# PSUM banks in four pairs: one instruction of VectorE, ScalarE or GpSimd takes two banks, and the low part of x is split on GpSimd

### What does this kernel compute?

```python
x = shift_tokens(x)
q, k, v = jnp.split(x @ Wqkv, 3, -1)                 # each 1024 wide, 16 heads of 64
q = l2norm(q) * qs ; k = l2norm(k) * ksc
q = q * cos * scale + rotate_half(q) * sin * scale
k = k * cos * inv   + rotate_half(k) * sin * inv
# per window of 32 queries: the 32 keys before it and its own 32
attn = softmax(where(mask, -big, q @ k.T * 8))
x = (attn @ v) @ Wo + x
x = ffn_layer(shift_tokens(x)) + x                   # layer norm, W1, gelu gate, W2
```

### What was edited?

The eight PSUM banks become four tensors of two banks each. Where two instructions took one bank each, one instruction now takes both: VectorE's two rotation products, the sums of squares, the score maxima and the normalisation of the output; ScalarE's copies out of `pt`, `px` and `pu` (not the squares and the exponentials); GpSimd's additions and multiplications. The semaphores count pairs: TensorE starts blocks 2 and 3 when the rotation of blocks 0 and 1 is finished as a pair, and both blocks of v when that of 2 and 3 is; the rotation starts when both blocks are squared. `sq` and `tmp` get twice the room. VectorE's order becomes rotation 0 and 1, sums of 0 and 1, rotation 2 and 3, sums of 2 and 3 in every step. The subtraction that makes x_lo moves from VectorE to GpSimd, behind the additions of the step before.

```diff
-        bank = [ctx.enter_context(nc.psum_tensor(f"bank{i}", [P, CW], F32)) for i in range(8)]
-        pu, pt, ps, px = bank[0:2], bank[2:4], bank[4:6], bank[6:8]
+        pu, pt, ps, px = (ctx.enter_context(nc.psum_tensor(f"p{name}", [P, 2, CW], F32)) for name in ("u", "t", "s", "x"))
+        bank = [two[:, i, :] for two in (pu, pt, ps, px) for i in range(2)]
...
+            def split_x(slot, t, l, pos):
+
+                at = slice(slot * P, (slot + 1) * P)
+                pool.wait_ge(xt_ready, t + l + 1)
+                pool.tensor_tensor(x_lo[:, at], xs_all[:, bass.ds(pos, P)], x_hi[:, at].bitcast(F32), ALU.subtract)\
+                    .then_inc(x_split, 1)
+
             def attention_step(part, j, t0, l, b, h):
 
                 t = t0 + j
                 if live(part, j)[0]:
-                    for c in range(QC):
-                        r = rt[:, j % 2, c, :]
-                        pool.wait_ge(u_read, t * QC + c + 1)
-                        pool.tensor_tensor(r, r, tmp[:, c % 2, :], ALU.add).then_inc(rope_done, 1)
+                    for g in range(2):
+                        r = flat2(rt[:, j % 2, 2 * g:2 * g + 2, :])
+                        pool.wait_ge(u_read, t * 2 + g + 1)
+                        pool.tensor_tensor(r, r, flat2(tmp[:, g, :, :]), ALU.add).then_inc(rope_done, 1)
+                    split_x(1 - j % 2, t + 1, l, next_tile(part, j, b, h))
                     pool.wait_ge(newton, (t + 1) * NEWTON)
-                    for c in range(QC):
-                        r = heads8(rt[:, j % 2, c, :])
-                        pool.wait_ge(rope_done, t * QC + c + 1)
-                        pool.tensor_tensor(r, r, per_head(rn[:, j % 2, c, :]), ALU.mult).then_inc(norm_done, 1)
+                    for g in range(2):
+                        r = heads8(flat2(rt[:, j % 2, 2 * g:2 * g + 2, :]))
+                        pool.wait_ge(rope_done, t * 2 + g + 1)
+                        pool.tensor_tensor(r, r, per_head(flat2(rn[:, j % 2, 2 * g:2 * g + 2, :])), ALU.mult).then_inc(norm_done, 1)
...
             def project(j, t, part, cs):
+                if cs[0] == 2:
+                    pe.wait_ge(u_read, t * 2 + 1)
+                elif cs[0] == 0 and part == "first" and j == 1:
+                    pe.wait_ge(u_read, t * 2)
+                elif cs[0] == 0 and (part != "first" or j > 1):
+                    pe.wait_ge(v_evac, t - 1)
                 for c in cs:
-                    if c >= 2:
-                        pe.wait_ge(u_read, t * QC + c - 1)
-                    elif part == "first" and j == 1:
-                        pe.wait_ge(u_read, t * QC - 1 + c)
-                    elif part != "first" or j > 1:
-                        pe.wait_ge(v_evac, t * 2 - 3 + c)
-                    three_terms(pu[c % 2], j, c, u_done)
+                    three_terms(c % 2, j, c).then_inc(u_done, 1)
 
             def project_values(j, t, turned_next):
 
+                pe.wait_ge(u_read, (t + int(turned_next)) * 2 + 2)
                 for g in range(2):
-                    pe.wait_ge(u_read, (t + int(turned_next)) * QC + 3 + g)
-                    three_terms(pu[g], j, QC + g, vu_done)
+                    mm = three_terms(g, j, QC + g)
+                mm.then_inc(vu_done, 1)
...
             def square(j, t, part, cs):
                 for c in cs:
                     act.wait_ge(u_done, t * QC + c + 1)
-                    if c >= 2 or part != "first" or j > 0:
-                        act.wait_ge(ss_ready, t * QC + c - 1)
-                    act.activation(sq[:, c % 2, :], pu[c % 2][:, :], ACT.Square).then_inc(sq_done, 1)
-
-            def values(j, g):
-                act.activation(v[:, j % 2, g, :], pu[g][:, :], ACT.Copy).then_inc(v_evac, 1)
+                    if c % 2 == 0 and (part != "first" or j > 0):
+                        act.wait_ge(ss_ready, t * 2 + c // 2 - 1)
+                    act.activation(sq[:, c // 2, c % 2, :], pu[:, c % 2, :], ACT.Square).then_inc(sq_done, 1)
+
+            def values(j):
+                act.activation(v[:, j % 2, :, :], pu[:, :, :], ACT.Copy).then_inc(v_evac, 1)
...
-                    act.wait_ge(vu_done, t * 2 - 1)
+                    act.wait_ge(vu_done, t)
                     if part != "first" or j > 1:
                         act.wait_ge(vs_done[j % 2], copied(l * (TPL // 2) + b * 2 + h + (j - 2) // 2))
                         apart(act)
-                    values(at[1], 0)
-                    act.wait_ge(vu_done, t * 2)
+                    values(at[1])
                     if has[0]:
                         stage(1 - j % 2, next_tile(part, j, b, h))
-                    values(at[1], 1)
...
-            def stage(j, t, l, b, h):
-
-                at = slice(j % 2 * P, (j % 2 + 1) * P)
-                dve.wait_ge(xt_ready, t + l + 1)
-                dve.tensor_tensor(x_lo[:, at], xs_all[:, bass.ds(b * SKEW + h * (2 * P) + j * P, P)], x_hi[:, at].bitcast(F32),
-                                  ALU.subtract).then_inc(x_split, 1)
-
             def rotate(j, t, part, cs, h):
 
-                for c in cs:
-                    u = pu[c % 2][:, :]
-                    r = rt[:, j % 2, c, :]
-                    k = 0 if c < 2 else 2
-                    dve.wait_ge(sq_done, t * QC + c + 1)
-                    if part != "first" or j > 1:
-                        dve.wait_ge(tr_done, (t - 2) * QC + c + 1)
-                    if c >= 2 or part != "first" or j > 0:
-                        dve.wait_ge(rope_done, t * QC + c - 1)
-                    dve.tensor_tensor(heads8(r), heads8(u), table(k, j, h), ALU.mult)
-                    dve.tensor_tensor(halves(tmp[:, c % 2, :]), halves(u)[:, :, ::-1, :],
-                                      table(k + 1, j, h).rearrange("p h (a d) -> p h a d", a=2), ALU.mult).then_inc(u_read, 1)
-
-            def sum_squares(j, t, part, cs):
-
-                for c in cs:
-                    dve.wait_ge(sq_done, t * QC + c + 1)
-                    if c == 0 and (part != "first" or j > 0):
-                        dve.wait_ge(newton, t * NEWTON)
-                    dve.tensor_reduce(ss[:, c, :], heads8(sq[:, c % 2, :]), AX_X, ALU.add).then_inc(ss_ready, 1)
+                g = cs[0] // 2
+                u = flat2(pu[:, :, :])
+                r = flat2(rt[:, j % 2, 2 * g:2 * g + 2, :])
+                k = 2 * g
+                dve.wait_ge(sq_done, t * QC + 2 * g + 2)
+                if part != "first" or j > 1:
+                    dve.wait_ge(tr_done, (t - 2) * 2 + g + 1)
+                if part != "first" or j > 0:
+                    dve.wait_ge(rope_done, t * 2 + g - 1)
+                apart(dve)
+                dve.tensor_tensor(heads8(r), heads8(u), table(k, j, h), ALU.mult)
+                dve.tensor_tensor(halves(flat2(tmp[:, g, :, :])), halves(u)[:, :, ::-1, :],
+                                  table(k + 1, j, h).rearrange("p h (a d) -> p h a d", a=2), ALU.mult).then_inc(u_read, 1)
+
+            def sum_squares(j, t, part, g):
+
+                dve.wait_ge(sq_done, t * QC + 2 * g + 2)
+                if g == 0 and (part != "first" or j > 0):
+                    dve.wait_ge(newton, t * NEWTON)
+                dve.tensor_reduce(flat2(ss[:, 2 * g:2 * g + 2, :]), heads8(flat2(sq[:, g, :, :])), AX_X, ALU.add)\
+                    .then_inc(ss_ready, 1)
...
             def maxima(j, t):
 
                 dve.wait_ge(s_done, t + 1)
-                for par in range(2):
-                    dve.tensor_reduce(mx[:, j % 2, par, :], heads8(ps[par][:, :]), AX_X, ALU.max, negate=True).then_inc(max_done, 1)
+                dve.tensor_reduce(flat2(mx[:, j % 2, :, :]), heads8(flat2(ps[:, :, :])), AX_X, ALU.max, negate=True).then_inc(max_done, 1)
...
-                if has[0]:
-                    stage(j, t, l, b, h)
                 if has[2]:
                     maxima(at[2], t - 2)
                 if has[0]:
                     rotate(j, t, part, (0, 1), h)
                 if has[4]:
                     dve.wait_ge(wo_done, t - 3)
-                    add_stream(px[0], (b - 1) * SKEW + h * (2 * P) + j * P, P, resid_done)
-                if has[0] and part == "first":
-                    sum_squares(j, t, part, (0, 1))
+                    add_stream(px[:, 0, :], (b - 1) * SKEW + h * (2 * P) + j * P, P, resid_done)
+                if has[0]:
+                    sum_squares(j, t, part, 0)
                     rotate(j, t, part, (2, 3), h)
-                    sum_squares(j, t, part, (2, 3))
-                elif has[0]:
-                    sum_squares(j, t, part, range(QC))
-                    rotate(j, t, part, (2, 3), h)
+                    sum_squares(j, t, part, 1)
                 if has[3]:
                     normalise(at[3], t - 3, part == "first")
```

More of the change, by code:

```diff
@@ L85, in build @@
         diag_lo = sb("diag_lo", [P, N], F32R)
-        sq = sb("sq", [P, 2, CW])
+        sq = sb("sq", [P, 2, 2, CW])
         rt = sb("rt", [P, 2, QC, CW])
```

(102 more changed lines are left out.)

61 lines of the change are left out of this document (31 added, 30 removed).

### What did one profiled run look like?

How to read it: one execution, slowest core, us unless ns; L and a number is a source line. 1 busy time by engine, 2 the same in 40 slices (tenths; PEclk the granted TensorE clock), 3 DMA queues, 4 the chain that set the end, 5 groups by cost and what they waited for, 6 DMA issues and landing times. The chain is left out here.

```text
span 3782.5 us, 168005 instructions
## 1 busy us (share of the span) xinstructions
PE 3308.6 (87%) x64464; PEld 2545.8 (67%) x64464; DVE 2982.3 (79%) x6906; ACT 2631.0 (70%) x9425; POOL 2097.7 (55%) x1958
## 2 busy tenths in 40 slices
PE   7599998889999979999888999997999998999986
PEld 4477777567777657777657777765777765777774
DVE  4688887688888578888668888758888857888866
ACT  4477777377777557777647777746777755888863
POOL 1455555665555555555465555555555556555643
PEclk9799999999999999999999999999999999999998
DMA  1011111011111111111102111201111111111110
GB/s 62 18 51 50 50 50 51 31 52 50 50 50 50 42 38 52 50 50 50 59 16 53 50 50 50 56 25 50 50 50 50 50 50 32 51 50 53 53 37 22
DMA packets 109797, 175.28 MB, mean 46 GB/s; under 512 B 26160, under 2 KB 32432, under 8 KB 108848
## 3 DMA queue, kind: packets, MB, share of 16 engines
q1 hardware_dynamic: 109616, 172.88, 16.8%
HBM read 19.69 MB, written 2.10 MB: 6 GB/s over the span
## 5 line engine op out<-in xcount | busy, mean ns | idle before, releaser
L421 POOL TENSOR_TENSOR rt<-rt,tmp 128x512 f32<-128x512 f32 x768 | 971.7, 1286 | 736.4 <-DVE tmp L1033 736.0
L426 POOL TENSOR_TENSOR rt<-rt,rn 128x512 f32<-128x512 f32 x768 | 786.4, 1053 | 526.4 <-DVE rn L1062 526.4
L839 ACT ACTIVATE pr<-bank,mx 128x64 f32<-128x64 f32 x3072 | 913.7, 335 | 9.9 <-DVE mx L1068 9.8
L581 PE MATMUL bank<-w_hi,x_lo 128*128 128x512 f32 x1152 | 536.4, 466 | 321.1 <-DVE tmp L1033 208.4
L830 ACT ACTIVATE sq<-bank 128x512 f32<-128x512 f32 x768 | 451.7, 600 | 375.6 <-PE bank L583 303.6
L839 ACT ACTIVATION_READ_ACCUMULATOR pr<-bank,mx 128x1 f32 x3072 | 704.2, 230 | 0.0
L1032 DVE TENSOR_TENSOR rt<-bank,tab 128x512 f32<-128x512 f32 x768 | 526.8, 686 | 200.3 <-ACT sq L830 189.5
L581 PEld LDWEIGHTS bank<-w_hi,x_lo 128*128 128x128 f32 x1152 | 219.5, 191 | 499.1 <-DVE tmp L1033 332.9
L1033 DVE TENSOR_TENSOR tmp<-bank,tab 128x512 f32<-128x512 f32 x768 | 522.4, 680 | 0.0
L1042 DVE TENSOR_REDUCE ss<-sq 128x8 f32<-128x512 f32 x768 | 490.8, 680 | 33.4 <-ACT sq L830 15.4
L583 PE MATMUL bank<-w_hi,x_hi 128*128 128x512 f32 x1152 | 461.3, 400 | 0.0
(11 more groups left out here) (129 smaller groups left out, 6365.2 us busy)
## 6 DMA issues: line engine op xcount, KB each, us to landing
vw<-v SPq DMA_DIRECT2D x768, 64.0 KB
vw<-v SPq DMA_DIRECT2D x384, 128.0 KB
vwx<-v SPq DMA_DIRECT2D x384, 128.0 KB
w_in<-wqkv SPq DMA_DIRECT2D x6, 1536.0 KB, 6.1
wo_s<-wo SPq DMA_DIRECT2D x6, 512.0 KB, 7.3
out<-x SPq DMA_DIRECT2D x8, 256.0 KB, 2.3
w_s<-w SPq DMA_DIRECT2D x6, 341.0 KB, 3.0
w_s<-w SPq DMA_DIRECT2D x6, 192.0 KB, 2.8
```

The costliest lines, as they stand in the source:

```text
L421: pool.tensor_tensor(r, r, tmp[:, c % 2, :], ALU.add).then_inc(rope_done, 1)
L426: pool.tensor_tensor(r, r, per_head(rn[:, j % 2, c, :]), ALU.mult).then_inc(norm_done, 1)
L581: nc.tensor.matmul(bank_[:, :], lo, w_h, start=True, stop=False)
L839: e = act.activation(pr[:, j % 2, c, par, :], ps[par][:, c * SLOTS:(c + 1) * SLOTS], ACT.Exp, bias=mx[:, j % 2, par, c:c + 1], accum_out=r ...
```

### How fast was the old version?

| what | before |
|---|---|
| median of three executions | 3788.52 us |
| profiled execution: its time, its span | 3784.48 us, 3782.5 us |
| busy share of the span: PE, DVE, ACT, POOL | 87%, 79%, 70%, 55% |
| busy in the stretch 1000 to 1100 us of the span (local attention): PE, DVE, ACT, POOL | 90.45, 86.53, 78.50, 59.04 us |
| granted TensorE clock there | 1.00 |
| VectorE on 128x512 from PSUM: product with a table, row maximum | 0.68 us, 0.68 us |
| VectorE on 64x128 (L1086) | 0.28 us |
| VectorE, x_lo, 128x128 (L1018) | 0.83 us mean |
| ScalarE, 128x512 out of PSUM (square) | 0.60 us |

### Faster or slower?

Slower: a run takes 1.4% more time than it did.

| | before | after |
|---|---|---|
| median of four executions | 3788.2 us | 3842.09 us |
| lowest and highest | 3787.51 to 3791.19 us | 3834.68 to 3843.47 us |
| span of the profiled execution | 3782.5 us | 3841.6 us |
| normalisation to normalisation, mean of the 28 steps that follow the first in each layer | 15.69 us | 15.80 us |

The ratio is 1.0137, with a 95% interval of 1.0119 to 1.0154: the changed kernel is slower by 1.4%.

The account below looks back on a forecast made before the run. A loop through three engines, no engine alone, sets the 15.69 us step; it grows 0.35 us, 67 us over 192 tiles, less some 10 at layer starts and ends: 3845 us, 8 times in 10 between 3765 and 3895.

Parts of the forecast that it names:

- Its times within a step: Attention step, from its first projection: rotation +2.7 us (was +2.02), projection 2 and 3 +5.15, its rotation +7.85, v's blocks +10.25.
- The term from v's blocks to the next projection: End of step: both v blocks still to do, 0.7 us more; TensorE's 5.38 us lose about 0.3, giving 5.1; step 16.05 us.
- the 0.3 us put in for it: TensorE's 5.38 us from v's blocks to the next projection were to lose about 0.3 us of waiting.
- The term for the first and last steps of the layers: First and last steps of a layer: shorter evacuations and additions return some 10 us.
- The prediction's 67 us: Attention steps: each 0.35 us longer, 16.05 us instead of 15.69, over 192 tiles.
- The way to a faster kernel that the prediction named: Both q squares ready when sum 0 ends, about +6.9: rotation 2 and 3 about 1 us earlier, step 15.05, 3665 us in all.
- under 0.1: VectorE products: one over 1024 columns takes about 1.21 us, so merging a pair saves under 0.1 us.

### Why was the prediction right?

- The main cause of the measured +54 us is the hand-over of the projection's two PSUM banks as a pair. With the rotation and the projections of the changed kernel waiting for one bank again, and the rotation's products split to 512 columns, it took 3543.76 us; with these waits put back, and still the products of 512 columns, 3874.24 us. The same waits put into the kernel before took it from 3786.61 to 3979.3 us. The prediction gave this cause and its mechanism: the rotation waits for the second square, and the next projection for the second bank.
- What hides most of that cost are gains of the other parts: x_lo, the low part of x, on GpSimd (3786.61 to 3691.31 us alone), with it the sums of q's squares behind q's rotation (to 3576.23 us; without the move of x_lo that order cost 15 us), with these the merged sums, maxima, normalisation, evacuations and GpSimd work (to 3543.76 us). Then the pair's waits (+330 us), and the rotation's products over 1024 columns (−32 us, to 3842.09 us). The prediction saw the first two and that they would be given back in the step.
- Its times within a step, counted from the first projection, were these: rotation at +2.7 us (measured +2.84), second projection +5.15 (+5.25), second rotation +7.85 (+7.91), v's blocks +10.25 (+10.32). That the sums moved behind the rotation would bring nothing, because the squares then come late, is what the trace of the changed kernel shows: the second rotation starts at +7.91 us where it started at +7.77.
- The term from v's blocks to the next projection was mis-sized: 5.8 us predicted (0.7 + 5.1), 5.54 us measured. The wait for x_lo was worth more than the 0.3 us put in for it: x_lo on GpSimd alone took 0.37 us off a steady step. So the steady step grew by 0.11 us on the mean and not by 0.35.
- The term for the first and last steps of the layers (the ramps) had the wrong sign: 10 us were to be returned there, and 41 of the 59 us between the two profiled executions were lost there. Taken one after the other, the parts of the change moved the 168 steady steps and the ramps (the time up to the first normalisation, the last three steps of each layer, and the way from one layer to the next) so, in the profiled executions:

| part, added to those above it | steady steps | ramps |
|---|---|---|
| x_lo on GpSimd | −61.7 us | −30.5 us |
| sums of q's squares behind q's rotation | −107.9 us | −7.4 us |
| merged sums, maxima, normalisation, evacuations, GpSimd work, with double room for `sq` and `tmp` | −58.8 us | +25.5 us |
| waits for the pair of banks | +282.0 us | +45.8 us |
| rotation's products over 1024 columns | −36.0 us | +7.9 us |

- So what failed in this term is its reason, shorter evacuations and additions: the merging of instructions lost time at the ramps, and the pair's waits, which the prediction took to cost a ramp step no more than a steady one, cost 46 us there. What was gained there came from x_lo. Why the merging lost 25.5 us there is open. That TensorE and VectorE take turns on the two banks where few tiles are in flight is what the timeline at the second layer's start shows: TensorE stood idle 4.91, 2.02, 2.43 and 2.50 us for the rotated pair there.
- The prediction's 67 us are 0.35 us for each of 192 tiles, so 59 us for the 168 steady steps, where 18 us were measured, and −2 us for the rest (8 us for the other 24 tiles, less the 10 us), where +41 us were measured. The two misses nearly cancel. That the time forecast, 3845 us against 3842.09 us, is closer than its parts is luck.
- The way to a faster kernel that the prediction named, q's squares ready when the first sum ends, did not come about in the changed kernel, since the squares wait for the pair. It is what happens where the banks are handed over singly: there the second rotation came 4.29 us after the first instead of 5.07, and the kernel took 3543.76 us.

The Trainium skill, "Perfetto Trace Analysis", section "Optimizing Scalar/DVE Operations", says that larger operations help an engine that is saturated, and that where VectorE is not saturated but causes bubbles on other engines, breaking up instructions may complete the work sooner. The runs agree: VectorE was busy 86.53 of 100 us in the kernel before, the rotation's merged products were worth 32 us, the waits that came with them cost 330. The Trainium skill, "PSUM — Partial Sum Buffer", section "PSUM bank collisions raise a hardware error", has the bank, by 32 partitions, as the unit that semaphores have to guard, so a pair of banks need not be handed over as one. No run here puts two engines on one bank at a time, so none shows the collision; that the single bank is enough as a unit of hand-over is what the kernel before and the run of 3543.76 us rest on.

### What carries over to other kernels?

Merge instructions for what lies off the loop that sets the step, and hand a small, much reused buffer (here two PSUM banks used three times a step) over in the smallest piece that its user can start on: a merged product saved some 0.06 us, and the wait that came with it cost TensorE about 1 us, twice a step. Before an expected gain is booked, follow the loop round through every engine, and look for other work of the same queue that the loop needs next: moving the sums brought nothing while x_lo stood behind them, and 115 us once it did not. Cost the ramps of each layer by themselves, for little else fills a wait there: merging that saved 59 us in the steady steps lost 26 us at the ramps.

### What did the runs show of the hardware?

A product of VectorE over 1024 columns and two PSUM banks took 1.22 us and the next started 1.14 us after it, where two of 512 columns take 1.20 us from start to start. So merging saves about 0.06 us for each pair, which the prediction had as "under 0.1". GpSimd gained more: one addition over 1024 columns took 2.39 us where two over 512 took 2.53 us.

The x_lo subtraction of 128x128 on VectorE, in the kernel before, took 0.29 us at 735.80 us, with GpSimd idle, and 1.18 us at 1001.08 us, beside a multiplication of GpSimd that began at 1001.07; in the run with the order of the sums alone it was again 1.18 us, at 1005.58 us, beside one that began at 1005.57. At 767.66 us in the kernel before it started 0.10 us ahead of GpSimd's multiplication and took 0.29 us. In the next step of the run with the order alone its row reads 0.60 us, after 0.67 us of idle time without a releaser, 1.27 us together, beside a multiplication that began at 1021.42. Both its inputs lie in SBUF. The products of the rotation, which read PSUM, keep their 0.68 us beside GpSimd. This fits what the Trainium skill says in "Perfetto Trace Analysis", section "Optimizing Scalar/DVE Operations", that GpSimd and VectorE share an SBUF read port; no run was made for it.

TensorE's clock at a layer's start, in the timeline of the kernel after and the stretch around it:

```profile
770.59 0.79 PE L597 MATMUL pu<-w_hi,x_lo 128*128 128x512 f32 x1 [4.91 <-DVE tmp L1037]
771.18 0.63 PE L598 MATMUL pu<-w_lo,x_hi 128*128 128x512 f32 x1
771.61 0.63 PE L599 MATMUL pu<-w_hi,x_hi 128*128 128x512 f32 x1
772.03 0.63 PE L597 MATMUL pu<-w_hi,x_lo 128*128 128x512 f32 x1
```

```profile
770.50:773.40 2.90, 2.81 (x7) 2.13 (x8) 1.16 (x2) 0.60 (x1) 2.39 (x1) 0.50 0.01 2
```

The granted clock is 0.50 there, which is 1.2 GHz, and matmuls of 512 columns start 0.43 us apart, where in the middle of a layer at 1.00 they start 0.23 us apart. This stretch follows an idle time of 4.91 us for the rotated pair, but the matmuls before it, from 762.76 us on, ran at the low clock too, after 3.01 us of waiting for x_lo; and in the kernel before the clock was 0.50 from 754 to 762 us as well, after TensorE had stood idle 5.73 us. What the changed kernel has alone are two later stretches, each behind waits for the pair:

```profile
792.22 0.50 PE L597 MATMUL pu<-w_hi,x_lo 128*128 128x512 f32 x1 [2.43 <-DVE tmp L1037]
...
803.25 0.60 PE L597 MATMUL pu<-w_hi,x_lo 128*128 128x512 f32 x1 [2.50 <-DVE tmp L1037]
```

```profile
793.00:797.00 4.00, 4.00 (x75) 2.41 (x74) 3.62 (x12) 1.22 (x2) 2.12 (x2) 0.57 0.08 18
804.00:807.00 3.00, 3.00 (x70) 1.94 (x68) 0.52 (x2) 1.57 (x5) 1.65 (x1) 0.52 0.00 0
```

The kernel before had 1.00 from 768 to 800 us. So a wait at a layer's start can be paid for a second time, in the matmuls behind it. How much of the 41 us this is, apart from the waits themselves, was not isolated.
